# Filler products on TensorE at both ends of the run, and new orders of the engines' lists

### What is the reference?

```python
t = patches(x) @ w_patch + b_patch                    # 768 -> 192
q, k, v = split(layernorm(t, g1, beta1) @ w_qkv)      # 12 heads of 64
t = softmax(q k^T * 64**-0.5) v @ w_out + b_out + t
h = gelu(layernorm(t, g2, beta2) @ w_ff1 + b_ff1) @ w_ff2 + b_ff2 + t

q, k, v = split(layernorm(h) @ W_qkv)                 # 12 heads of 16
a = softmax(mix(q k^T * 16**-0.5, W_l) + b_l)
a = mix(a, W_w) + b_w
a = a + lamb * (3 * (a - eye) @ a + a)
h = h + (a v) @ W_proj + b_proj

xq = clip(round(layernorm(h) / 0.02), -128, 127)
out = h + (xq @ weight_int8) * 0.0002 + bias
```

### Which lines change?

TensorE's list gets two kinds of fillers, each of two products of 384 columns that nobody reads: 16 early ones, up to the third tile, and 40 late ones, in the last stages. The lists of all engines are also put in a new order; the operations in them, the fillers aside, stay the same. The core of the diff:

```diff
@@ GpSimd @@
-            norm1(*step_args(1)); carry1(*step_args(1)); norm2(*step_args(0))
-            carry2(*step_args(0)); softmax1(*step_args(1)); norm1(*step_args(2))
-            norm3(*step_args(0)); norm2(*step_args(1)); carry2(*step_args(1))
-            carry1(*step_args(2))
+            norm1(*step_args(1))
             mixing()
-            key_blocks(*step_args(0)); v_share(*step_args(0)); carry3(*step_args(0))
+            carry1(*step_args(1)); norm2(*step_args(0)); carry2(*step_args(0))
+            softmax1(*step_args(1)); norm3(*step_args(0)); norm1(*step_args(2))
+            norm2(*step_args(1)); key_blocks(*step_args(0)); v_share(*step_args(0))
+            carry3(*step_args(0)); carry2(*step_args(1)); carry1(*step_args(2))
...
@@ ScalarE @@
             weight_hi(1, wqkv_hi[:, :, 1, :], wqkv_f[:, :, 1, :])
+            weight_hi(2, wqkv_hi[:, :, 2, :], wqkv_f[:, :, 2, :])
             q_copy(*first)
-            weight_hi(2, wqkv_hi[:, :, 2, :], wqkv_f[:, :, 2, :])
             k_copy(*first)
...
@@ VectorE @@
             shift1(*first)
+            weight_lo(3, wo_lo[:, :, :], wo_f[:, :, :], wo_hi[:, :, :])
             v_copy(*first)
             dve.wait_ge(blocks_zeroed, 1)
             softmax1(*first)
-            weight_lo(3, wo_lo[:, :, :], wo_f[:, :, :], wo_hi[:, :, :])
...
@@ TensorE @@
+            def early_filler(n):
+
+                if n == 0:
+                    pe.wait_ge(w_hi_split, 1)
+                keep_warm(2, b2_psum)
+
+            def late_filler(n):
+
+                if n == 0:
+                    for j in range(2):
+                        pe.wait_ge(S["v_ready"][j], TILES)
+                keep_warm(2, a1_psum)
+
...
             tr1(*first)
             keep_warm(WARM[1])
+            early_filler(0); early_filler(1); early_filler(2)
+            early_filler(3); early_filler(4); early_filler(5)
+            early_filler(6)
             for j in range(2):
                 queries(*first, j)
+            early_filler(7)
             keys(*first)
...
+            patch(*step_args(1)); flip_probs(*step_args(0)); early_filler(8)
+            early_filler(9); attend(*step_args(0)); tr1(*step_args(1))
+            early_filler(10); early_filler(11); project_out(*step_args(0))
+            queries(*step_args(1), 0); queries(*step_args(1), 1); keys(*step_args(1))
...
+            apply_twice(*step_args(4)); values(*step_args(7)); mproject(*step_args(4))
+            late_filler(0); mlp_up(*step_args(6), 0); mlp_up(*step_args(6), 1)
+            late_filler(1); late_filler(2); late_filler(3)
...
+            mscores(*step_args(7)); apply_twice(*step_args(6)); late_filler(7)
+            mproject(*step_args(6)); late_filler(8); late_filler(9)
+            late_filler(10); late_filler(11); late_filler(12)
+            late_filler(13); late_filler(14); late_filler(15)
+            late_filler(16); late_filler(17); late_filler(18)
+            tr4(*step_args(6)); late_filler(19); late_filler(20)
+            ffn(*step_args(6)); flip_mprobs(*step_args(7)); late_filler(21)
+            late_filler(22); mix2(*step_args(7)); flip_mixed(*step_args(7))
+            late_filler(23); late_filler(24); apply_once(*step_args(7))
+            late_filler(25); late_filler(26); apply_twice(*step_args(7))
+            late_filler(27); mproject(*step_args(7)); late_filler(28)
+            late_filler(29); late_filler(30); late_filler(31)
+            late_filler(32); late_filler(33); late_filler(34)
+            late_filler(35); late_filler(36); tr4(*step_args(7))
+            late_filler(37); ffn(*step_args(7)); late_filler(38)
+            late_filler(39)
```

More of the change, by code:

```diff
@@ L558, in _ @@
[L558 to L569, removed]
@@ new lines, in _ @@
+            gelu_table(*step_args(0)); gelu(*step_args(0)); exp1(*step_args(1))
+            v_copy(*step_args(1)); exp_table(*step_args(0)); pt_copy(*step_args(1))
+            o_split(*step_args(1), 0); o_split(*step_args(1), 1); y_split(*step_args(0))
+            h1_affine(*step_args(2)); q_copy(*step_args(2)); h2_affine(*step_args(1))
+            k_copy(*step_args(2)); key_blocks(*step_args(0)); mv_split(*step_args(0))
+            gelu_table(*step_args(1)); gelu(*step_args(1)); exp1(*step_args(2))
@@ new lines, in _ @@
+            v_copy(*step_args(2)); exp_table(*step_args(1)); exp2(*step_args(0))
+            pt_copy(*step_args(2)); y_split(*step_args(1)); r_copy(*step_args(0))
+            o_split(*step_args(2), 0); o_split(*step_args(2), 1); key_blocks(*step_args(1))
+            a_copy(*step_args(0)); mv_split(*step_args(1)); at_copy(*step_args(0))
+            h1_affine(*step_args(3)); q_copy(*step_args(3)); h2_affine(*step_args(2))
+            c_copy(*step_args(0)); exp2(*step_args(1)); k_copy(*step_args(3))
@@ new lines, in _ @@
+            gelu_table(*step_args(2)); gelu(*step_args(2)); exp1(*step_args(3))
+            exp_table(*step_args(2)); v_copy(*step_args(3)); pt_copy(*step_args(3))
+            y_split(*step_args(2)); r_copy(*step_args(1)); o_split(*step_args(3), 0)
+            o_split(*step_args(3), 1); a_copy(*step_args(1)); at_copy(*step_args(1))
+            h1_affine(*step_args(4)); gelu_table(*step_args(3)); q_copy(*step_args(4))
+            k_copy(*step_args(4)); key_blocks(*step_args(2)); mv_split(*step_args(2))
@@ new lines, in _ @@
+            c_copy(*step_args(1)); h2_affine(*step_args(3)); gelu(*step_args(3))
+            exp1(*step_args(4)); exp2(*step_args(2)); v_copy(*step_args(4))
+            exp_table(*step_args(3)); pt_copy(*step_args(4)); r_copy(*step_args(2))
+            o_split(*step_args(4), 0); o_split(*step_args(4), 1); y_split(*step_args(3))
+            a_copy(*step_args(2)); at_copy(*step_args(2)); h1_affine(*step_args(5))
+            gelu_table(*step_args(4)); q_copy(*step_args(5)); key_blocks(*step_args(3))
@@ new lines, in _ @@
+            mv_split(*step_args(3)); c_copy(*step_args(2)); k_copy(*step_args(5))
+            h2_affine(*step_args(4)); gelu(*step_args(4)); exp_table(*step_args(4))
+            exp1(*step_args(5)); exp2(*step_args(3)); v_copy(*step_args(5))
+            pt_copy(*step_args(5)); y_split(*step_args(4)); r_copy(*step_args(3))
+            o_split(*step_args(5), 0); o_split(*step_args(5), 1); a_copy(*step_args(3))
+            h1_affine(*step_args(6)); q_copy(*step_args(6)); key_blocks(*step_args(4))
@@ new lines, in _ @@
+            q_copy(*step_args(7)); key_blocks(*step_args(5)); at_copy(*step_args(4))
+            mv_split(*step_args(5)); k_copy(*step_args(7)); h2_affine(*step_args(6))
+            c_copy(*step_args(4)); exp1(*step_args(7)); v_copy(*step_args(7))
+            exp2(*step_args(5)); gelu_table(*step_args(6)); gelu(*step_args(6))
+            exp_table(*step_args(6)); pt_copy(*step_args(7)); y_split(*step_args(6))
+            o_split(*step_args(7), 0); o_split(*step_args(7), 1); r_copy(*step_args(5))
@@ new lines, in _ @@
+            key_blocks(*step_args(6)); mv_split(*step_args(6)); a_copy(*step_args(5))
+            at_copy(*step_args(5)); h2_affine(*step_args(7)); exp2(*step_args(6))
+            c_copy(*step_args(5)); gelu_table(*step_args(7)); gelu(*step_args(7))
+            exp_table(*step_args(7)); r_copy(*step_args(6)); y_split(*step_args(7))
+            a_copy(*step_args(6)); at_copy(*step_args(6)); key_blocks(*step_args(7))
+            mv_split(*step_args(7)); c_copy(*step_args(6)); exp2(*step_args(7))
@@ L606, in _ @@
+            r_copy(*step_args(7)); a_copy(*step_args(7)); at_copy(*step_args(7))
+            c_copy(*step_args(7))
         @block.vector
@@ new lines, in _ @@
+            y_split(*step_args(0)); h1_split(*step_args(2)); attended(*step_args(1))
+            norm2(*step_args(1)); q_copy(*step_args(2)); h2_split(*step_args(1))
+            k_copy(*step_args(2)); key_blocks(*step_args(0)); shift1(*step_args(2))
+            shift2(*step_args(0)); v_copy(*step_args(2)); softmax1(*step_args(2))
+            softmax2(*step_args(0)); front_sum(*step_args(1)); moments3(*step_args(1))
+            pt_copy(*step_args(2)); norm3(*step_args(1)); y_split(*step_args(1))
@@ new lines, in _ @@
+            r_copy(*step_args(0)); o_split(*step_args(2), 0); o_split(*step_args(2), 1)
+            embed(*step_args(3)); key_blocks(*step_args(1)); norm1(*step_args(3))
+            at_copy(*step_args(0)); attended(*step_args(2)); norm2(*step_args(2))
+            h1_split(*step_args(3)); z_blocks(*step_args(0)); shift2(*step_args(1))
+            q_copy(*step_args(3)); h2_split(*step_args(2)); k_copy(*step_args(3))
+            projected(*step_args(0)); shift1(*step_args(3)); quantise(*step_args(0))
@@ new lines, in _ @@
+            softmax2(*step_args(1)); v_copy(*step_args(3)); softmax1(*step_args(3))
+            front_sum(*step_args(2)); quantised(*step_args(0)); moments3(*step_args(2))
+            norm3(*step_args(2)); result(*step_args(0)); pt_copy(*step_args(3))
+            r_copy(*step_args(1)); embed(*step_args(4)); y_split(*step_args(2))
```

(120 more changed lines are left out.)

197 lines of the change are left out of this document (37 added, 160 removed).

### What does the profiler show before the change?

One profiled execution on the slowest core, in us unless ns is written; L12 is line 12 of the kernel. 1 busy time (PEld: TensorE's weight loads), 2 busy tenths in 40 slices (PEclk: granted clock), 3 DMA queues, 4 the chain that ended last, 5 costly groups with the idle time before them and its releaser, 6 DMA issues.

```text
span 289.0 us, 8444 instructions
## 1 busy us (share of the span) xinstructions
PE 244.7 (85%) x3508; PEld 202.3 (70%) x3508; DVE 185.6 (64%) x415; ACT 135.5 (47%) x319; POOL 89.5 (31%) x146
## 2 busy tenths in 40 slices
PE   2677688889989999999999999999996986784771
PEld 2455477768877989968896889689965955652660
DVE  3445666567865895787767957886788676545113
ACT  1264335547645654836483656735563645430100
POOL 1100502337244072353235324452316216016001
PEclk9999969999999999999999999999999999997555
DMA  5993100010020001000200000000000000000000
GB/s 178 402 347 78 54 2 3 4 54 2 2 57 1 5 13 59 2 3 2 70 2 2 4 13 2 3 16 2 2 3 0 16 2 1 16 3 14 0 1 14
DMA packets 5195, 10.53 MB, mean 36 GB/s; under 512 B 1381, under 2 KB 2629, under 8 KB 5157
## 3 DMA queue, kind: packets, MB, share of 16 engines
q1 hardware_dynamic: 5156, 9.99, 10.8%
HBM read 9.20 MB, written 0.79 MB: 35 GB/s over the span
## 4 chain that ended last, share of the span: by engine, by line
PE 57%; issue 17%; DVE 12%; POOL 8%; ACT 4%; DMA 1%; SPq 0%; POOLq 0%; DVEq 0%
PE b_psum L930 14%; PE a_psum L967 9%; PE a_psum L930 8%; PE b_psum L1113 5%; POOL p L316 3%; PE b_psum L1122 2%; PE b_psum L1138 2%; DVE xn L653 2%; PE a_psum L1008 2%; PE b_psum L957 2%; PE a_psum L925 2%; POOL p L351 2%; PE a_psum L926 2%; PE a_psum L927 2%; PE b_psum L1096 2%
## 5 line engine op out<-in xcount | busy, mean ns | idle before, releaser
L300 POOL TENSOR_TENSOR ve<-mv,eps_c 128x1 f32<-128x1 f32 x32 | 6.2, 192 | 77.1 <-DVE mv L648 77.1
L316 POOL TENSOR_TENSOR p<-e,row_inv 128x768 f32<-128x768 f32 x8 | 13.5, 1691 | 49.4 <-DVE row_inv L719 49.4
L967 PE MATMUL a_psum<-h1s_hi,wqkv_hi 128*128 128x128 f16 x96 | 21.7, 226 | 2.9 <-DVE h1s_rest L685 2.3
L930 PE MATMUL a_psum<-wp_f,x_f 128*128 128x192 f32 x96 | 19.2, 355 | 5.5 <-DMA wp_f<-in_w_patch 5.4
L1113 PE MATMUL b_psum<-mkw,mq_f 97*64 97x384 f32 (+1 forms) x128 | 22.4, 491 | 0.3 <-issue 0.3
L967 PE MATMUL a_psum<-h1s_hi,wqkv_lo 128*128 128x128 f16 x96 | 21.6, 225 | 0.0
L967 PE MATMUL a_psum<-h1s_lo,wqkv_hi 128*128 128x128 f16 x96 | 21.6, 225 | 0.0
L967 PE MATMUL a_psum<-h1s_rest,wqkv_hi 128*128 128x128 f16 x96 | 21.5, 224 | 0.0
L967 PE MATMUL a_psum<-h1s_rest,wqkv_lo 128*128 128x128 f16 x96 | 21.5, 224 | 0.0
L443 ACT ACTIVATE h<-a_psum,channels_c 128x128 f32<-128x128 f32 (+1 forms) x32 | 12.8, 453 | 18.5 <-PE a_psum L957 18.4
L930 PEld LDWEIGHTS a_psum<-wp_f,x_f 128*128 128x128 f32 x96 | 17.4, 208 | 5.9 <-issue 5.7
(11 more groups left out here) (166 smaller groups left out, 775.6 us busy)
## 6 DMA issues: line engine op xcount, KB each, us to landing
x_f<-in_x SPq DMA_DIRECT2D x8, 384.0 KB, 3.1
wqkv_f<-in_w_qkv SPq DMA_DIRECT2D x3, 768.0 KB, 8.9
w_f<-in_w_ff SPq DMA_DIRECT2D x1, 768.0 KB, 9.8
out_h<-res SPq DMA_DIRECT2D x8, 96.0 KB, 1.6
wp_f<-in_w_patch SPq DMA_DIRECT2D x1, 576.0 KB, 4.1
wo_f<-in_w_out SPq DMA_DIRECT2D x1, 576.0 KB, 8.9
w_f<-in_w_ff SPq DMA_DIRECT2D x1, 576.0 KB, 12.3
mw_f<-in_mw_qkv SPq DMA_DIRECT2D x1, 432.0 KB
```

The lines of the kernel that those rows point to most:

```text
L300: nc.gpsimd.tensor_tensor(ve[:, :], mv[:, 1:2], eps_c[:, :], ALU.add).then_inc(ve_ready, 1)
L316: nc.gpsimd.tensor_tensor(p1[:, :, :].rearrange("p (a b) m -> p b a m", b=2), e1_banks, inv.to_broadcast([P, 2, PAIRS, TOKENS]), ALU.mult) ...
L930: return nc.tensor.matmul(dst, a, b, start=first, stop=last)
L967: last = nc.tensor.matmul(ps, left, right, start=(n == 0), stop=(n == len(steps) - 1))
```

### How fast was the old version?

| what | before |
|---|---|
| median of 2 runs | 290.24 us (289.36 to 291.13) |
| the profiled execution | 291.08 us, span 289.0 us |
| TensorE busy (matmul) | 244.7 us, 85% of the span |
| VectorE, ScalarE, GpSimd busy | 185.6, 135.5, 89.5 us |
| mean granted clock of TensorE | 0.943 |
| chain that ended last | TensorE 57%, issue 17%, VectorE 12%, GpSimd 8%, ScalarE 4% |

### Faster or slower?

Run time went down by 3.6%.

The changed kernel took 280.46 us, the median of 11 runs (277.12 to 284.05), against 290.25 us for the kernel before (10 runs). The ratio is 0.9635 with an interval of 0.9594 to 0.9677: 3.65% faster, about 10.6 us. The ratio leaves out three of the 11 runs that were in the slow state (281.8 to 284.1 us), which is why the two medians lie only 9.8 us apart. The profiled execution took 278.78 us with a span of 277.0 us, where that of before took 291.08 us with 289.0 us, so the two traces are 12.0 us apart.

What follows compares the result with a forecast made beforehand. Bound by an engine-to-engine chain at both ends, with TensorE's clock lowered, and by TensorE in the middle; 5.1 + 1.1 + 1.9 + 0.8 - 0.5 - 1.0 = 7.4 us saved, from 290.2 to 282.8 us, range 279.0 to 287.5.

Steps and rivals of the forecast that it cites:

- the tail: Last part, from 265 us: fillers hold TensorE's clock at 1.00, saving 5.1 us, plus 1.1 us for the last 9 us.
- the new orders: New orders of the lists: a saving of 0.8 us, either sign possible, since TensorE is busy nearly throughout in the middle.
- The prediction's only way for this: Tail clock falls all the same, fillers overrun gaps by 2 us, moved weight copies delay the first tile 2 us: 292 us.
- The start: Window from 40 to 50 us: 8.78 us of products at clock 0.78 become about 6.8 at 1.00, saving 1.9 us.
- The overruns: Fillers running past the waits they fill: a charge of 0.5 us in the tail and 1.0 us at the start.

Runs made afterwards that it cites:

- run 48: Not a follow-up run: the words say that TensorE had run 48 products of 16 columns ahead of the clock's fall from 245.6 us.

### Why was the prediction right, and which of its terms were not?

The time was forecast at 282.8 us with a range from 279.0 to 287.5, and measured at 280.46 us. The direction and the range held, but the saving was not made up as the prediction had it: the tail gave less than forecast and the new orders more, and that these two errors nearly cancel is luck.

**The main cause.** The 10.6 us have two sources of about the same worth, and they overlap. The new orders of the lists, without any filler, took 282.8 us in place of 290.2. The fillers, in the lists of before, took 283.4 us. The fillers work by holding TensorE's clock, above all in the tail; of the gain by the orders, 1.8 us are shown to come from taking operations of VectorE and GpSimd apart that had blocked each other, and the rest is read from traces. Together they took 280.5, since both remove the same fall of the clock near 40 us (about 2 us), and since in the whole change short falls of the clock took part of the late fillers' gain back (about 3 us).

**The tail: mechanism right, yield too high.** The prediction put the tail at 6.2 us, if fillers hold TensorE's clock at 1.00 there. With the fillers alone in the old lists, the stretch from GpSimd's last softmax product (the exponentials times the inverse of their row sums) to the end went from 23.28 to 17.04 us, 6.24 us, with the clock 1.00 in all of it. With the new orders and no filler it stayed at 23.28 us. In the whole change it came to 18.48 us, 4.80 us less than before, because the clock was still halved from 262.6 to 266.1 us. A second stretch of half clock, from 245.6 to 249.0 us, cost 1.7 us ahead of the tail, where the kernel before had lost nothing, so 3.1 of the 6.2 us were left; with the late fillers but no early ones it cost 2.8 us.

The prediction's only way for this was a clock that falls in the tail all the same, together with overruns; the runs showed short falls, and TensorE was busy through nearly all of each. Why they come is open. Ahead of the one from 245.6 us TensorE had waited 0.96 us and then run 48 products of 16 columns, but the kernel before and the fillers in the old lists have the same wait and the same products, without a fall behind them. The falls are not tied to the late fillers for certain: with the new orders and the early fillers alone there was one of the same length, from 230.0 to 233.4 us. Nor are they tied to the new orders: of the four runs of the fillers in the old lists, two had a mean granted clock of 0.994, as in the profiled one (282.6 and 281.2 us), and two of 0.982 (284.4 and 284.2 us), so the clock was at half for longer there, at places that no trace shows.

**The start: right size, but the new orders bring it without the fillers.** The prediction gave 1.9 us for the products between 40 and 50 us. With the fillers alone, the stretch between the first two tiles' softmax products went from 24.35 to 22.24 us, 2.1 us, and the granted clock from 40 to 45 us from 0.55 to 1.00. But in all three profiled kernels with the new orders and no early fillers the clock was 1.00 there as well (their other runs have no trace). TensorE's waits in that place, of the kernel before:

```profile
36.19 0.44 PE L957 MATMUL a_psum<-ident,xn 128*128 128x128 f32 x2 [2.08 <-DVE xn L653]
...
38.68 0.29 PE L967 MATMUL a_psum<-h1s_hi,wqkv_hi 128*128 128x128 f16 x1 [1.20 <-DVE h1s_rest L685]
```

and with the new orders and no filler:

```profile
31.51 0.93 PE L931 MATMUL a_psum<-pt_f,v_f 64*64 64x64 f32 x48 [1.15 <-DVE pt_f L661]
33.20 0.44 PE L958 MATMUL a_psum<-ident,xn 128*128 128x128 f32 x2 [0.76 <-DVE xn L654]
...
35.70 0.23 PE L968 MATMUL a_psum<-h1s_hi,wqkv_hi 128*128 128x128 f16 x1 [0.30 <-DVE h1s_rest L686]
```

The new list has the first tile's attention products ahead of the second tile's transposes, and the output projection ahead of the second tile's queries, so TensorE works where it had waited 2.08 and 1.20 us. That this order is what spares the fall is argued from the waits; it was not tried by itself. The 16 early fillers then have nothing left to do: 280.5 us with them and 280.7 without.

**The overruns: charged too high.** The prediction charged 0.5 us in the tail and 1.0 us at the start. In the tail the fillers fit: a wait of 3.76 us became 0.19 us, and the gain of 6.24 us without any loss is what the prediction had worked out before the charge. At the start, GpSimd's softmax product of the first tile began at 30.91 us with the fillers and at 30.73 without in the old lists, 0.2 us later, and at 28.22 and 27.82 in the new ones, 0.4 us.

**The new orders: the step that failed.** The prediction put them at 0.8 us with either sign, because TensorE is busy nearly throughout in the middle. That much was right: from the second to the eighth tile's softmax product the stretch took 162.58 us before and 162.01 with the new orders alone. But the lists also order both ends, and there they brought 7.4 us by themselves, and 2.9 us on top of the fillers (283.4 to 280.5). By stage, new orders alone against before:

- 1.8 us by the two moves of VectorE alone (288.3 against 290.1): its weight split and its bias copy no longer stand beside GpSimd's softmax products of the first two tiles, which took 2.46 and 2.24 us and now take 1.47. With the two moves undone in the new lists, the products took 2.46 and 2.24 us again, and the kernel 286.1 us in place of 282.8. The prediction did not look at GpSimd's row for these products, which the page before has on the chain with 3% of the span: 13.5 us for eight, 1691 ns each on the mean.
- About 2.1 us by the fall of the clock near 40 us that no longer comes (the worth of that fall is taken from the fillers in the old lists).
- About 1.2 us more between the first two softmax products (4.29 in all, less 2.1 and less 0.98 for the first product). Their cause was not tried. In the kernel before VectorE split weights of the MLP (0.95 and 0.94 us) ahead of the second tile's `h1s_rest`, for which TensorE waited 1.20 us; the new list has that split later.
- About 1.8 us from the last tile's softmax product to its sum `h`: 25.89 us before, 24.12 with the new orders. Here VectorE is the one that is slowed, and it stands on the chain. Timeline of GpSimd and VectorE before, at the last tile:

```profile
217.66 1.47 POOL L316 TENSOR_TENSOR p<-e,row_inv 128x768 f32<-128x768 f32 x1
217.79 1.46 DVE L653 TENSOR_SCALAR xn<-h,mv,rs 128x192 f32<-128x192 f32 x1
219.09 1.52 POOL L351 TENSOR_TENSOR p<-e,mrow_inv 128x768 f32<-128x768 f32 x1
219.28 1.45 DVE L806 TENSOR_SCALAR xr<-xn 128x192 f32<-128x192 f32 x1
220.77 0.26 DVE L809 TENSOR_SCALAR xc<-xr 128x192 f32<-128x192 f32 x1
```

and after:

```profile
209.37 0.55 DVE L654 TENSOR_SCALAR xn<-h,mv,rs 128x192 f32<-128x192 f32 x1
209.96 0.53 DVE L807 TENSOR_SCALAR xr<-xn 128x192 f32<-128x192 f32 x1
210.34 1.49 POOL L316 TENSOR_TENSOR p<-e,row_inv 128x768 f32<-128x768 f32 x1
210.53 1.41 DVE L810 TENSOR_SCALAR xc<-xr 128x192 f32<-128x192 f32 x1
```

The same normalisation stood beside two long products of GpSimd before (1.46 and 1.45 us), and beside one after (1.41 us); TensorE's wait for it went from 1.24 to 0.28 us in the kernel with the new orders alone. This one was read from the traces, not tried alone.

The rest of the 7.4 us, about 0.5, lies ahead of the first softmax product. There the traces differ by 2 to 3 us for another reason, which is most likely chance: whether TensorE's clock is up for the twelve warming products of the first tile (products whose result nobody reads, in both kernels). They took 4.02 us before and 2.12 us after:

```profile
11.87 4.02 PE L935 MATMUL b_psum<-wqkv_hi 128*128 128x384 f16 x12 [2.33 <-ACT wqkv_hi L436]
```

```profile
11.47 2.12 PE L936 MATMUL b_psum<-wqkv_hi 128*128 128x384 f16 x12 [1.67 <-ACT wqkv_hi L436]
```

No list differs ahead of them in what feeds them. With the new orders they took 2.12 us in three traces and 3.33 and 3.76 us in two others; in all three traces of the old lists they were slow (3.64 to 4.02 us). So 2.5 of the 12.0 us between the two profiled executions are mostly luck of that pair: among the traces with slow warming products, the first softmax product began at 30.0 and 30.1 us with the new orders and at 30.3 to 30.9 with the old. The medians, 9.8 us apart, average over it in part.

### What carries over to other kernels?

When lists of several engines are reordered, look at the ends of the run stage by stage, even if the middle is bound by one engine, and look in each engine's rows for one operation that takes half again as long as its equals: what runs beside it on VectorE or GpSimd may be movable at no cost. Fillers pay where TensorE waits for microseconds and its own time is on the chain, here the last 25 us; where an order had shortened such waits, at the start, they added nothing. Before a gain of some microseconds is put down to a change, cut several traces at the same marks, so that a clock that rose early by chance is not counted as the change's work.

### What did the runs show of the hardware?

Operations of VectorE and GpSimd that run side by side can block each other, and here the one that started second waited. GpSimd's product of 1.47 us took 2.46 us when VectorE's `wo_lo` of 1.29 us had begun 0.16 us ahead of it, and VectorE's `xn`, mostly 0.38 us, took 1.46 us when GpSimd's product had begun 0.13 us ahead. The Trainium skill, "SBUF — State Buffer", section "SBUF: two separate sides", says that the two share a pair of ports as an exclusive lock, which only some of VectorE's operations take (those in a two-port mode, or with two inputs in SBUF against a GpSimd operation that reads SBUF), and that the one that starts first holds it for its whole instruction; the traces agree: 1.33 of the 2.46 us lie behind the end of `wo_lo`.

The granted clock in the windows reads 1.00 from the very start of the run, but the first twelve patch products took 4.18 us in the traces before and after, and the same twelve of the second tile 2.11 us. These are the rows of before:

```profile
5.37 4.18 PE L930 MATMUL a_psum<-wp_f,x_f 128*128 128x192 f32 x12 [5.37 <-DMA wp_f<-in_w_patch]
...
30.50 2.11 PE L930 MATMUL a_psum<-wp_f,x_f 128*128 128x192 f32 x12
```

So the first level of the clock is the lower one, 1.2 GHz, and until the clock first changes only the products' own durations show it. When it first rose to 2.4 GHz varied between traces by over 4 us: before 11.47 us in the kernel after, whose twelve warming products took 2.12 us from there on, and not before 15.9 us in the kernel before, where they took 4.02 us from 11.87 us on. The Trainium skill, "TensorE: Matmul & The Clock Gate", section "What's actually happening", says that the lower clock is the default and that the point of the rise varies from run to run, by 500 ns to either side; the traces agree, but the variation here is larger.

In three of the five traces with slow warming products the clock had risen and fell again: it reads 0.50 there, behind waits of 2.6 to 2.8 us, where the three traces with quick ones had waited 0.9 to 1.7 us. The window of the fillers in the old lists:

```profile
13.00:14.00 1.00, 1.00 (x5) 0.50 (x4) 0.86 (x1) 0.00 (x0) 0.00 (x0) 0.50 1.03 402
```

A busy TensorE does not always keep the higher clock. From 246 to 256 us, with the late fillers and the new orders, it was busy for 10.00 of 10.00 us at a granted clock of 0.66. The clock fell at 248.3 us; the last wait ahead of that was one of 0.96 us, which ended at 245.75 us. Nothing in these runs explains that.
